# One hand-off of the softmax maxima for each batch, in place of two

## The diff under test

The maxima of both halves are still taken half by half, into one `rowmax` whose halves now lie next to each other under each part. The split, the transpose, the copy and the transfer are done once for each batch, for both halves: the split after the second half's maxima, the transpose ahead of the last value products of the slot, one copy, and two DMAs (one for each group of 64 partitions of `qk_all`) in place of four. The transposed scores of both halves wait on one semaphore.

```diff
-        rowmax = [sb(f"rowmax{u}", [128, 2, 2, PARTS, QUAD]) for u in range(2)]
+        rowmax = [sb(f"rowmax{u}", [128, 2, PARTS, 2, QUAD]) for u in range(2)]
...
-        maxT = [[sb(f"maxT{u}_{g}", [2 * PARTS * QUAD, S], bf16) for g in range(2)] for u in range(2)]
+        maxT = [sb(f"maxT{u}", [2 * PARTS * HALF, S], bf16) for u in range(2)]
...
-            def load_max(b, g):
-                sp.wait_ge(maxT_ok, 2 * b + g + 3)
+            def load_max(b):
+                sp.wait_ge(maxT_ok, b + 2)
                 pair, w = (b + 1) // 2, (b + 1) % 2
                 for h in range(2):
-                    dst = qk_all[64 * h + EXTRA:64 * h + PARTS * STEP:STEP, pair, QUAD * g:QUAD * (g + 1), 0, w * S:(w + 1) * S]
-                    sp.dma_start(dst, maxT[w][g][PARTS * QUAD * h:PARTS * QUAD * (h + 1), :]).then_inc(max_in[g], 16)
+                    dst = qk_all[64 * h + EXTRA:64 * h + PARTS * STEP:STEP, pair, :, 0, w * S:(w + 1) * S]
+                    sp.dma_start(dst, maxT[w][PARTS * HALF * h:PARTS * HALF * (h + 1), :]).then_inc(max_in, 16)
...
                 if nxt:
-                    load_max(b, 0)
+                    load_max(b)
                 pair, part = EARLY + (b + 1) // 2, (b + 1) % 2 * 3
                 if pair < PAIRS:
-                    stack(pair, part, part + 1)
-                if nxt:
-                    load_max(b, 1)
-                if pair < PAIRS:
-                    stack(pair, part + 1, part + 3)
+                    stack(pair, part, part + 3)
...
-                    max_rows(0)
                 if now:
                     exps(1)
...
                 if nxt:
-                    max_rows(1)
+                    max_rows()
...
-                if nxt:
-                    if not (prev2 or route):
-                        dve.drain()
-                    split_max(0)
...
                 if nxt:
-                    split_max(1)
+                    split_max()
...
                 def scores_T(g):
                     wait(pe, probs_ok, 2 * b + g)
-                    pe.wait_ge(max_in[g], 32 * (b + 1))
+                    if g == 0:
+                        pe.wait_ge(max_in, 32 * (b + 1))
...
                 if now:
                     times_v(0)
-                if nxt:
-                    wait(pe, maxT_ok, 2 * b + 2)
-                    transpose_max(0)
                 if route:
                     ranks()
...
                     t.matmul(bank[6][:, 0:D], attT[:, :], wo_sb[:, :], start=True, stop=True).then_inc(wo_mm, 1)
+                if nxt:
+                    if prev2:
+                        pe.wait_ge(x2T_ok, b - 1)
+                    else:
+                        wait(pe, maxT_ok, b + 1)
+                    transpose_max()
                 if now:
                     times_v(1)
-                if nxt:
-                    if not prev2:
-                        pe.wait_ge(maxT_ok, 2 * b + 3)
-                    transpose_max(1)
```

More of the change, by code:

```diff
@@ L112, in xattn_ffn @@
         qk_all = sb("qk_all", [128, PAIRS, HALF, 2, 2 * S], bf16)
-        rowmax = [sb(f"rowmax{u}", [128, 2, 2, PARTS, QUAD]) for u in range(2)]
-        upper = [m[:, :, :, :, :].rearrange("t g h a i -> t (g h a i)").bitcast(bf16)[:, 1::2].rearrange(
-            "t (g h a i) -> t g h a i", g=2, h=2, a=PARTS) for m in rowmax]
-        maxT = [[sb(f"maxT{u}_{g}", [2 * PARTS * QUAD, S], bf16) for g in range(2)] for u in range(2)]
+        rowmax = [sb(f"rowmax{u}", [128, 2, PARTS, 2, QUAD]) for u in range(2)]
+        upper = [m[:, :, :, :, :].rearrange("t h a g i -> t (h a g i)").bitcast(bf16)[:, 1::2].rearrange(
+            "t (h a g i) -> t h a g i", g=2, h=2, a=PARTS) for m in rowmax]
+        maxT = [sb(f"maxT{u}", [2 * PARTS * HALF, S], bf16) for u in range(2)]
         probsT = [sb(f"probsT{g}", [128, 2, 4, S]) for g in range(2)]
@@ L185, in xattn_ffn @@
         unused_ok = sem("unused_ok")
-        max_in = [sem("max_in0"), sem("max_in1")]
+        max_in = sem("max_in")
         a_mm, max_ok, maxparts_ok, maxT_mm, maxT_ok = (
@@ L532, in exps, with max_rows @@
                                  scale=float(HD) ** -0.5).then_inc(probs_ok, 1)
-                def max_rows(g):
-                    act.wait_ge(maxT_mm, 2 * b + g + 3)
-                    a.copy(maxT[1 - u][g][:, :], bank[7][0:2 * PARTS * QUAD, 0:S // 2].bitcast(bf16)).then_inc(maxT_ok, 1)
+                def max_rows():
+                    act.wait_ge(maxT_mm, b + 2)
+                    a.copy(maxT[1 - u][:, :], bank[7][0:2 * PARTS * HALF, 0:S // 2].bitcast(bf16)).then_inc(maxT_ok, 1)
                 if now:
@@ L663, in maxes, with split_max @@
                     dve.wait_ge(a_mm, 2 * b + g + 3)
-                    v.tensor_reduce(rowmax[w][:, g, :, 0, :],
+                    v.tensor_reduce(rowmax[w][:, :, 0, g, :],
                                     scores[:, :, :].rearrange("t h (j k) -> t h j k", j=QUAD), X, ALU.max
                                     ).then_inc(max_ok, 1)
-                def split_max(g):
-                    v.tensor_tensor(rowmax[w][:, g, :, 1, :], rowmax[w][:, g, :, 0, :], upper[w][:, g, :, 0, :],
-                                    ALU.subtract)
+                def split_max():
+                    part = lambda m, a: m[:, :, a, :, :].rearrange("t h g i -> t h (g i)")
+                    v.tensor_tensor(part(rowmax[w], 1), part(rowmax[w], 0), part(upper[w], 0), ALU.subtract)
                     dve.drain()
-                    v.tensor_tensor(rowmax[w][:, g, :, 2, :], rowmax[w][:, g, :, 1, :], upper[w][:, g, :, 1, :],
-                                    ALU.subtract).then_inc(maxparts_ok, 1)
+                    v.tensor_tensor(part(rowmax[w], 2), part(rowmax[w], 1), part(upper[w], 1), ALU.subtract
+                                    ).then_inc(maxparts_ok, 1)
                 if nxt:
@@ L895, in ranks, with transpose_max @@
                              ).then_inc(rank_mm, 1)
[L897 to L900, removed]
+                def transpose_max():
+                    pe.wait_ge(maxparts_ok, b + 2)
+                    t.transpose(bank[7][0:2 * PARTS * HALF, 0:S // 2].bitcast(bf16), upper[w][:, :, :, :, :].rearrange(
+                        "t h a g i -> t (h a g i)"), ident_bf[:, :]).then_inc(maxT_mm, 1)
                 if nxt:
@@ L919, in slot_fn @@
                 if prev2:
-                    if nxt:
-                        pe.wait_ge(maxT_ok, 2 * b + 3)
+                    pe.wait_ge(maxT_ok, min(b + 1, B))
                     pe.wait_ge(x2n_ok, b - 1)
```

## The computation

```python
# attention, q = layernorm(x), k = v = ctx
scores = jnp.einsum('bhqd,bhkd->bhqk', qh, kh) / jnp.sqrt(jnp.float32(Hd))
attn = jax.nn.softmax(scores, axis=-1)
out = jnp.einsum('bhqk,bhkd->bhqd', attn, vh)
x = x + (out.transpose(0, 2, 1, 3).reshape(B, S, D) @ Wo.T + bo)
# experts, n = layernorm(x)
top1 = jnp.argmax(jax.nn.softmax(n @ router_w + router_b), axis=-1)
for i in range(E):
    a, g = jnp.split(n @ w1[i] + b1[i], 2, axis=-1)
    y = (a * jax.nn.sigmoid(g)) @ w2[i] + b2[i]
    x = x + jnp.where((top1 == i)[..., None], y, 0.0)
```

## Baseline

| | |
|---|---|
| time, median of 3 runs | 282.84 us (279.47 to 282.95) |
| the profiled execution, time | 281.9 us |
| its span | 280.2 us |
| TensorE matmul busy | 195.0 us (70%) |
| VectorE busy | 158.1 us (56%) |
| ScalarE busy | 123.7 us (44%) |
| GpSimd busy | 133.1 us (47%) |
| mean granted TensorE clock | 0.81 of full speed |
| chain that ended last, by engine | PE 32%, POOL 18%, issue 18%, DVE 9%, SPq 8% |

### Profiler output for the unedited kernel

The page is one execution under the profiler, slowest core; times in us unless marked ns, Lnnn a source line. Parts: engine busy times, 40 slices in busy tenths (PEclk is TensorE's granted clock), DMA queues, the critical chain, the costliest instruction groups (busy, mean ns, idle before and its releaser), DMA issues.

```text
span 280.2 us, 6845 instructions
## 1 busy us (share of the span) xinstructions
PE 195.0 (70%) x1995; PEld 151.0 (54%) x1995; DVE 158.1 (56%) x543; ACT 123.7 (44%) x318; POOL 133.1 (47%) x384
## 2 busy tenths in 40 slices
PE   8008872037776859678685868632999999999981
PEld 2007861025544636455453545421489999999971
DVE  6779867024667666656576664435144555565560
ACT  2004870025564544545364544230166656656630
POOL 1026895000114465656657567665225655655642
PEclk9655996556997795977789596555999999999996
DMA  5930199942222111323434342101321222222000
GB/s 152 316 110 0 41 238 241 217 95 62 65 72 59 43 42 65 120 91 112 154 114 154 114 128 91 54 0 48 103 61 56 65 65 76 56 65 61 17 10 1
DMA packets 30853, 25.47 MB, mean 91 GB/s; under 512 B 3283, under 2 KB 28756, under 8 KB 30816
## 3 DMA queue, kind: packets, MB, share of 16 engines
q1 hardware_dynamic: 29024, 21.48, 29.0%
q0 software_dynamic: 1504, 3.17, 3.2%
q10 hardware_dynamic: 288, 0.37, 0.6%
HBM read 12.32 MB, written 6.66 MB: 68 GB/s over the span
## 4 chain that ended last, share of the span: by engine, by line
PE 32%; POOL 18%; issue 18%; DVE 9%; SPq 8%; POOLq 4%; ACT 3%; DMA 3%; DVEq 2%; ACTq 1%
PE bank L991 7%; SPq L309 7%; PE scores L975 5%; POOL tile_rows L434 5%; DVE rowmax L664 4%; PE bank L871 3%; PE scoresT L975 3%; PE scores L984 3%; PE scoresT L984 3%; POOL rstd L445 3%; PE scores L850 2%; POOLq L285 2%; POOL rstd L392 2%; PE bank L938 1%; PE bank L935 1%
## 5 line engine op out<-in xcount | busy, mean ns | idle before, releaser
L664 DVE TENSOR_REDUCE rowmax<-scores 128x8 f32<-128x1024 f32 x32 | 39.0, 1219 | 26.2 <-PE scores L850 26.2
L530 ACT ACTIVATE probsT<-scoresT 128x1024 f32<-128x1024 f32 x32 | 32.7, 1021 | 18.9 <-PE scoresT L860 18.7
L484 POOL DMA_INDIRECT out<-final,numbers x23 | 22.6, 984 | 30.8 <-DVE final L784 30.8
L536 ACT COPY maxT<-bank 24x128 bf16<-24x128 bf16 x32 | 8.2, 255 | 46.7 <-PE bank L899 46.7
L871 PE MATMUL bank<-probsT,vpad 128*32 128x128 f32 x512 | 26.9, 343 | 2.0 <-ACT probsT L530 1.8
L443 POOL TENSOR_TENSOR var<-mv,eps 128x1 f32<-128x1 f32 x16 | 3.1, 191 | 52.9 <-DVE mv L689 52.8
L991 PE MATMUL bank<-w_sb,ctx_all 128*128 x184 | 25.5, 281 | 2.0 <-DVE final L784 1.5
L775 DVE SCALAR_TENSOR_TENSOR ctx_all<-scores,columns_sb,sig 128x128 f32<-128x128 f32 x48 | 13.6, 344 | 19.6 <-ACT sig L596 19.6
L991 PEld LDWEIGHTS bank<-w_sb,ctx_all 128*128 128x128 f32 x184 | 22.3, 191 | 3.7 <-issue 2.7
L860 PE MATMUL scoresT<-qk_all 64*128 64x128 bf16 x256 | 15.6, 254 | 12.6 <-DMA qk_all<-maxT 12.5
L923 PE MATMUL bank<-ident,x 128*128 128x128 f32 x16 | 5.6, 350 | 21.7 <-DVE x L716 21.7
(11 more groups left out here) (173 smaller groups left out, 506.1 us busy)
## 6 DMA issues: line engine op xcount, KB each, us to landing
qk_all<-w_sb SPq DMA_DIRECT2D x48, 128.0 KB, 3.3
w_sb<-w SPq DMA_DIRECT2D x8, 512.0 KB, 3.5
got<-tile_rows SPq DMA_DIRECT2D x23, 129.0 KB, 2.0
tile_rows<-empty SPq DMA_DIRECT2D x5, 516.0 KB, 7.0
w_sb<-w SPq DMA_DIRECT2D x8, 256.0 KB, 3.8
qk_all<-maxT SPq DMA_DIRECT2D x64, 3.0 KB
x_all<-x SPq DMA_DIRECT2D x1, 768.0 KB, 8.7
ctx_all<-ctx SPq DMA_DIRECT2D x1, 768.0 KB, 10.6
```

The costliest lines, as they stand in the source:

```text
L484: g.indirect_dma_start(out, bass.IndirectOffsetOnAxis(numbers[k][:, :], 0), final[k][:, :], None, bounds_check=TOKENS - 1, oob_is_err=Fals ...
L530: a.activation(probsT[g][:, :, :, :].rearrange("k h j q -> k (h j q)"), scoresT[:, :, :].rearrange("k h q -> k (h q)"), ACT.Exp, scale=flo ...
L664: v.tensor_reduce(rowmax[w][:, g, :, 0, :], scores[:, :, :].rearrange("t h (j k) -> t h j k", j=QUAD), X, ALU.max).then_inc(max_ok, 1)
```

## Measured

The kernel now needs 10.1% more time.

The changed kernel takes 310.46 us (median of 4 runs, 309.73 to 310.58) against 282.57 us before (median of 4, 279.47 to 282.95): a ratio of 1.101 with a 95% interval of 1.093 to 1.109, so 28 us slower. The profiled execution has a span of 307.7 us against 280.2.

A forecast was written before the change was run, and what follows sets the result against it. The late hand-off was to delay in-order TensorE in five early slots, while GpSimd's routing chain sets the even slot of routed pairs and absorbs part there: 282.8 + 8 + 8, near 298 us, range 289 to 305.

The forecast's parts named there:

- The direction: Whole kernel: the late hand-off delays TensorE at each slot's start, so the kernel gets slower, chance 0.84.
- The stall's size: Start of a slot on TensorE: transposed scores could start near 72.9 instead of 71.10, 1.8 us late.
- What it costs by itself: Late hand-off over all slots: 8 us for five slots ahead of steady routing plus 8 us for six routed pairs.
- GpSimd's slack: Routed pairs, set by GpSimd's routing chain: absorbs between 1.22 and 2.40 of 3.2 us, leaving about 1.3 us each.
- the 0.3 us credited for the removed work: Each batch: one split, transpose, copy and pair of transfers fewer saves some 0.3 us on each engine.
- The count of slots: Slots that pay for the late hand-off: five ahead of the steady routing, then six routed pairs.
- the term for the clock: TensorE: a slower clock after longer waits would add a little; no number given.
- The strongest way to the other side: GpSimd's slack swallows both delays of each pair and the first slots lose only 1 us each: 287 us.

## Afterwards

### Why the prediction was wrong

The main cause of the 28 us: the only hand-off of the maxima now starts at the end of the slot, and TensorE stands still for it, 1.75 us in each of 15 slots, in a closed loop of copy, transfer and TensorE's work that sets the length of the slot. At a like clock this costs 9 to 13 us. With it the granted clock in the slots fell from 0.81 to 0.58 of 2.4 GHz, and the other 15 to 19 us go with that. With the wait for the arrival taken away (the maxima sent to a tile that nobody reads) and all else of the change kept, the kernel took 283.6 us at a clock of 0.78 in the slots.

- The direction was right: the prediction had the late hand-off stall TensorE at the head of each slot. That the place does it and not the merging is shown by the kernel before with its two hand-offs kept apart and both moved to the end of the slot, 308.6 us.
- The stall's size was right: transposed scores 1.8 us late were forecast, and the idle time before them is 26.3 / 15 = 1.75 us (1.3 to 2.2 us). The closeness is in part luck, as the forecast took each batch of value products at a mean of 0.84 us, and in the slots they take 1.08 us at half clock and 0.64 us at full.
- What it costs by itself was put at 16 us: 1.6 us in each of five slots without steady routing, and 1.3 us in each of six routed pairs, where GpSimd's slack absorbs the rest. (1.8 us less the 0.3 us credited for the removed work is 1.5 us, not 1.6; it changes the sum by about 1 us.) With filling products in both the changed kernel and the kernel before, both at a clock of 0.91 in the slots, the difference is 4.15 / 3 = 1.4 us for each of the first three slots, which route nothing, and 5.1 / 5 = 1.0 us for each pair, 9.3 us in all. With two filling products the changed kernel's slots ran at 0.78, as those of the kernel that does not wait did, and these two differ by 296.8 - 283.6 = 13.2 us. So the term was somewhat high. The count of slots was too high too: slot 0 gains no wait, as its first transfer held TensorE for about 12 us before the change too.
- **The step that failed** is the term for the clock. The prediction let a slower clock "add a little" and put no number on it; 15 to 19 of the 28 us go with it, more than half of the loss. Four bf16 products of 512 columns, of no use but to fill the wait, brought the changed kernel's clock in the slots back to 0.91 and its time down by 22.4 us to 288.1 us. The same products in the kernel before, in its wait for the normalised x, gave 4.0 us, which leaves 27.9 - 9.3 = 18.6 us for the clock; by the difference of 13.2 us at 0.78 it is 14.7 us. TensorE's busy time, 19.4 us longer, fits in size. The fillings stand at different places in the slot and take some time of their own, so none of this is good to tenths.
- The two parts can't be taken as prices that simply add up. With the single hand-off moved forward in the slot, the clock in the slots was still only 0.68, and the kernel took 287.8 us: a low clock costs little where no closed loop sets the slot, and much where one does.
- What it is in the wait that lowers the clock stays open. Filling it or taking it away restores the clock, but the kernel before had 21.7 us of waits for the normalised x (15, up to 2.5 us) at a clock of 0.81 in the slots, and the kernel that does not wait for the maxima had 24.0 us of them (15, up to 3.2 us) at 0.78. Neither the sum nor the length of these waits by itself tells these from the changed kernel at 0.58.
- Why the clock weighs so much more here than before: before the change TensorE's speed was partly hidden behind GpSimd's routing (18% of the chain that ended last, 4% in the changed kernel). In the changed kernel GpSimd waits (67.9 us for the statistics, 52.8 us before) and nearly everything that TensorE does in a slot stands in the closed loop. At half clock four transposes take 1.11 us in place of 0.66, sixteen value products 1.08 in place of 0.64, eight scores 0.61 in place of 0.40, and the loop pays each in full.
- The strongest way to the other side was 287 us, with GpSimd's slack swallowing the delays. The changed kernel came near that only with its clock held (288.1 us), and even then the slack did not swallow them: each pair was 1.0 us longer than in the kernel before at a like clock.
- The removed split, transpose, copy and transfers were credited with 0.3 us a slot. No gain from it is to be seen: without the wait for the arrival the kernel is still at 1.008 of the kernel before (1.005 to 1.012). The number of hand-offs was no cost that can be measured; their place is one.

The Trainium skill (TensorE: Matmul & The Clock Gate, HAM oscillation — how this bites in real kernels) tells of a matmul kernel that falls back to the slow clock in every tile because its pieces of work are shorter than the waits for DMA between them. The page has waits of about 3 to 5 us there. The runs here agree in so far as a wait for a transfer in each turn of a loop goes with a low clock. They differ in that the waits are of 1.3 to 2.2 us only, and TensorE's busy time in a slot (89.82 us in 13 slots, 6.9 us each) is longer than the wait and not shorter.

### What to carry to other kernels

Before joining two hand-offs into one, look at where the joined one must start: it leaves with the later part, and what the early part fed will wait. If transfer, in-order engine and copy then form a closed loop, each turn is their sum, and work saved elsewhere buys nothing. And when a change puts a new wait of TensorE into such a loop, put a price on the clock as well as on the wait, as all of TensorE's work in the loop is paid at that clock. Products of no use that fill part of the wait are a quick way to see how much of a loss goes with the clock.

### What the runs showed of the hardware

- The granted clock of this kernel's slots can be moved by what TensorE does in one short stretch of each: with 15 waits of 1.3 to 2.2 us the changed kernel held 1.2 GHz through whole slots (several of its slots show 0.50 from end to end), and with four bf16 products of 512 columns ahead of each wait, 1.04 us together in most slots, it was granted 0.84 and 0.94 of 2.4 GHz in the two stretches measured. Added work made the kernel 22.4 us faster.
- Waits of like sum and length in another place did not have this effect: 24.0 us in 15 waits for the normalised x, up to 3.2 us, left the kernel without the wait for the maxima at 0.78.
- The kernel before was not free of this: the same four products in its wait for the normalised x took it from 282.85 to 278.81 us, at a clock of 0.91 in place of 0.81 in the slots.
- A transfer between two places of the core's own memory took 2.65 us from the end of the copy to its first reader with 24 rows (12 in each of two DMAs), and 2.78 us with 48, each read in one slot; over the slots of the kernel with 48 rows it took 2.7 to 3.4 us.
